# A mixture-of-experts kernel: three slots of routed weights in place of two, and raw weights that land inside a slot

## The chip, the cores and the metric

The kernel runs on one core of one Trainium2 chip. The metric is the device time of one execution in microseconds (us), lower is better. A core has TensorE (PE in the profile), VectorE (DVE), ScalarE (ACT), GpSimd (POOL) and SyncE (SP), each with its own queue of instructions; they run beside each other and are ordered by semaphores alone. DMAs are issued from the queues of SP, ACT and POOL.

## The reference

Two blocks follow each other, each behind a layernorm and each added to `x` with a `tanh` gate:

```python
x = x + tanh(g_xattn) * xattn(layernorm(x), fside, ctx)   # two int8-style linears per batch, silu(gate) * up between
x = x + tanh(g_ffn) * ffn(layernorm(x))

def ffn(x):                                   # 2048 tokens of 512, H = 352, 16 experts, TOP_K = 4
    scores = sigmoid(gate_w @ x) + gate_b
    weights, indices = top_k(scores, 4); weights = weights / weights.sum(-1)
    shared_out = (silu(x @ w1_shared) * (x @ w3_shared)) @ w2_shared
    h3 = silu((x @ w1_routed[e]) * (x @ w3_routed[e]))     # for every expert e
    routed_out = sum over the 4 chosen e of weight[e] * (h3 @ w2_routed[e])
    return shared_out + routed_out
```

An expert's weights are w1 and w3 (512 x 352 each) and w2 (352 x 512), all fp32. Nothing tells the size of an expert before the gate has run.

## The kernel before, in words

**Head.** The first block runs batch by batch, the shared expert in between, in an order written out by hand for each engine. POOL scatters each token's normalised row to DRAM (`dispatched`), once per chosen expert, so that an expert's tokens lie together. DVE then works out tables (`tables`, `more_tables`): at which tile each expert starts (`tab_start`), each tile's expert and slot (`tab_slot`), how many weights must be ready for a tile (`tab_need`), how many stores an expert's end stands for (`tab_stored`).

**Tile stage.** There are always 79 tiles of 128 tokens, each of one expert; what the experts don't fill is padding at the end. For tile t, SP loads `x_in`; PE transposes it (L1183), ACT rounds it to `xr_hi` (L1239), DVE takes the rest, `xr_lo` (L2115); PE multiplies it with w1 and w3, 24 matmuls in two halves (L724, semaphore `d_h`); ACT and DVE form the product and silu; PE transposes that (L732); ACT and DVE split it into `ht_hi` and `ht_lo`; PE multiplies with w2, 9 matmuls (L741, semaphore `d_y`), one step later; DVE scales by the routing weight into `y_out` (L2140); SP stores it to `expert_out` (L396). Step t of PE holds the first half of tile t's hidden matmuls, the transposes of tile t-1's product and of tile t+1's input, the second half, and the projection of tile t-1.

**Weights.** fp32 products are built from a rounded part (hi) and a rest (lo), so each expert's weights are split on POOL: a cast (L501, L517) and a subtract (L503, L519) for w1, w3 (`fill_half`) and w2 (`fill_out`). A ring of two slots holds hi and lo; one buffer, `raw13` and `raw2`, takes the weights as they come from DRAM. Fill 0 is the shared expert, fill n is routed expert n-1. `refill(n)` waits until the hidden matmuls of expert n-3 are done (`d_h` against `tab_start[n-2]`), splits w1 and w3 out of the raw buffer, issues their loads for the next fill (L477), waits for `d_y`, splits w2 and issues its load (L481, L483). ACT waits for `ready1` and `ready3` before it rounds the tile in front (L1583), and for `ready2` before `ht_hi` (L1576); thereby PE waits too. POOL's queue is in order: whatever stands behind a waiting fill waits with it.

**Tail.** POOL gathers: for each of the four choices k, sorted by expert, and each of the 16 token tiles, an indirect DMA adds rows of `expert_out` to `acc` (L685). Pass k waits until expert 12+k is stored (`y_stored` against `tab_stored`). Twelve gathers of pass 0 come ahead of the last fill (n = 16), four behind it, then passes 1 and 2. In pass 3 eight gathers add to `acc` and ACT stores those tiles; the last eight go to a buffer (`landing`, L700), DVE adds them (L2165) and SP stores them. The kernel ends when they and all tiles' stores have landed.

## Time and profile before

| | us |
|---|---|
| runs | 880.12, 881.11, 881.02 (median 881.02) |
| profiled execution, from its first to its last instruction | 879.3 |
| PE busy | 785.8 (89%) |
| POOL busy | 521.8 (59%) |
| DVE, ACT busy | 454.9 (52%), 301.6 (34%) |
| first hidden matmul of a routed tile | at 317.13 |
| granted TensorE clock, mean | 0.971 |

Of the profiled execution its span is the time that is printed. Busy shares are averages over three stages that follow each other (the head to 317 us, tiles, and gathers beside the last tiles), so they don't tell which engine sets the time in one of them; the chain of what ended last, and what each engine waited for, do.

### The profile page before, as it was taken

The page shows a single profiled execution, that of the slowest core. Times are in us where ns is not written, and L with a number is a line of the kernel's source. Part 1 is how long each engine was busy: PE and PEld are TensorE (multiplying, and loading weights), DVE is VectorE, ACT ScalarE, POOL GpSimd, SP SyncE. Part 2 cuts the span into 40 slices and gives each one's busy share as a digit, 9 for nine tenths or more (in the row PEclk, how much of TensorE's full clock was granted, in tenths as well). Part 3 has the DMA queues.
Part 4 walks back from the last instruction along what each step waited for, and adds up shares of the span by engine and source line. Part 5 has one row for each costly group of instructions (what it writes and reads, how often), then busy time and mean ns, then how long its engine had stood idle before and what let it go on. Part 6 is the DMA issues. An engine that isn't in the chain of part 4 may idle for free.

```text
span 879.3 us, 17127 instructions
## 1 busy us (share of the span) xinstructions
PE 785.8 (89%) x4685; PEld 701.8 (80%) x4694; DVE 454.9 (52%) x909; ACT 301.6 (34%) x586; POOL 521.8 (59%) x377
## 2 busy tenths in 40 slices
PE   4778779987797979999999999999899999999992
PEld 3655667766585869999999999998799999999991
DVE  5898788889866633333333333333333433333333
ACT  1537247367433222333233323332223332322220
POOL 1323567485756782250787653594981388878882
PEclk9898999999889999999999999999899999999997
DMA  8355483497123425252456445363563259779999
GB/s 302 113 200 192 154 317 142 164 372 289 62 84 147 173 83 177 85 171 74 147 185 195 129 136 183 97 204 114 167 216 130 73 182 221 179 157 221 216 211 322
DMA packets 68347, 153.56 MB, mean 175 GB/s; under 512 B 6720, under 2 KB 8768, under 8 KB 68320
## 3 DMA queue, kind: packets, MB, share of 16 engines
q0 software_dynamic: 23888, 70.86, 29.6%
q1 hardware_dynamic: 32768, 59.03, 19.9%
q10 hardware_dynamic: 11664, 23.33, 7.2%
q8 instruction: 15, 0.25, 0.1%
q14 instruction: 12, 0.10, 0.0%
HBM read 85.43 MB, written 67.76 MB: 174 GB/s over the span
## 4 chain that ended last, share of the span: by engine, by line
PE 48%; POOL 20%; DVE 16%; issue 6%; ACT 4%; DMA 2%; ACTq 1%; POOLq 1%; SPq 0%; DVEq 0%
PE bank L724 25%; PE bank L741 13%; POOL acc L685 9%; POOL ring_lo L503 4%; PE bank L1183 3%; PE bank L732 2%; PE bank L854 2%; DVE amax L1669 2%; POOL dispatched L562 2%; POOL ring_lo L519 2%; POOL ring_hi L501 2%; ACTq L1342 1%; PE bank L749 1%; DMA landing<-expert_out,out_row 1%; DMA wa<-in_fside_BxS2xS_dram 1%
## 5 line engine op out<-in xcount | busy, mean ns | idle before, releaser
L724 PE MATMUL bank<-ring_hi,xr_hi 128*128 x632 | 161.8, 337 | 9.0 <-DVE xr_lo L2115 9.0
L724 PE MATMUL bank<-ring_lo,xr_hi 128*128 x632 | 154.4, 326 | 0.0
L724 PE MATMUL bank<-ring_hi,xr_lo 128*128 x632 | 154.2, 325 | 0.0
L501 POOL CAST ring_hi<-raw 128x1408 fp32r<-128x1408 f32 x34 | 46.8, 1376 | 168.5 <-PE bank L724 150.3
L1239 ACT ACTIVATE ht_hi<-bank 128x384 fp32r<-128x384 f32 x95 | 46.6, 491 | 231.7 <-PE bank L732 227.8
L724 PEld LDWEIGHTS bank<-ring_hi,xr_hi 128*128 128x128 f32 x632 | 109.7, 190 | 16.8 <-issue 10.4
L2124 DVE TENSOR_TENSOR ht_lo<-bank,ht_hi 128x384 fp32r<-128x384 f32 x79 | 44.1, 558 | 151.5 <-ACT ht_hi L1239 151.4
L741 PE MATMUL bank<-ring_hi,ht_hi 112*128 (+3 forms) x285 | 114.8, 403 | 4.0 <-ACT spare L1334 2.7
L741 PE MATMUL bank<-ring_lo,ht_hi 112*128 (+3 forms) x285 | 112.5, 395 | 0.0
L724 PEld LDWEIGHTS bank<-ring_hi,xr_lo 128*128 128x128 f32 x632 | 112.1, 189 | 0.0
L724 PEld LDWEIGHTS bank<-ring_lo,xr_hi 128*128 128x128 f32 x632 | 112.0, 189 | 0.0
L741 PE MATMUL bank<-ring_hi,ht_lo 112*128 (+3 forms) x285 | 112.0, 393 | 0.0
L503 POOL TENSOR_TENSOR ring_lo<-raw,ring_hi 128x1408 fp32r<-128x1408 f32 x34 | 110.2, 3240 | 2.8
L2140 DVE TENSOR_SCALAR y_out<-bank,tile_weight 128x512 f32<-128x512 f32 x79 | 59.3, 751 | 99.8 <-PE bank L741 99.8
L685 POOL DMA_INDIRECT acc<-expert_out,out_row x56 | 86.8, 1550 | 19.8 <-issue 19.8
L2115 DVE TENSOR_TENSOR xr_lo<-bank,xr_hi 128x512 fp32r<-128x512 f32 x79 | 54.6, 691 | 64.9 <-ACT xr_hi L1239 64.4
L1239 ACT ACTIVATE xr_hi<-bank 128x512 fp32r<-128x512 f32 x79 | 47.2, 598 | 56.9 <-issue 37.5
L741 PEld LDWEIGHTS bank<-ring_hi,ht_hi 112*128 112x128 f32 (+1 forms) x285 | 53.5, 188 | 13.7 <-issue 5.1
L741 PEld LDWEIGHTS bank<-ring_hi,ht_lo 112*128 112x128 f32 (+1 forms) x285 | 53.5, 188 | 13.2
L741 PEld LDWEIGHTS bank<-ring_lo,ht_hi 112*128 112x128 f32 (+1 forms) x285 | 54.0, 189 | 8.6
L519 POOL TENSOR_TENSOR ring_lo<-raw,ring_hi 128x1536 fp32r<-128x1536 f32 x17 | 59.7, 3511 | 1.4
L545 POOL TENSOR_TENSOR wa<-wa,s_row 128x512 f32<-128x512 f32 x20 | 25.3, 1290 | 56.1 <-ACT s_row L1239 56.0
(233 smaller groups left out, 1331.5 us busy)
## 6 DMA issues: line engine op xcount, KB each, us to landing
raw<-in_L_ffn_w_routed_dram POOLq DMA_DIRECT2D x32, 704.0 KB, 5.5
x_in<-dispatched SPq DMA_DIRECT2D x79, 264.0 KB, 2.8
expert_out<-zero_rows ACTq DMA_DIRECT2D x9, 2304.0 KB, 14.7
expert_out<-y_out SPq DMA_DIRECT2D x79, 256.0 KB, 2.0
raw<-in_L_ffn_w_routed_dram POOLq DMA_DIRECT2D x16, 448.0 KB
dispatched<-zero_rows SPq DMA_DIRECT2D x1, 4224.0 KB, 29.3
acc<-in_x_dram SPq DMA_DIRECT2D x4, 1024.0 KB, 11.3
raw<-in_L_ffn_w_routed_dram POOLq DMA_DIRECT2D x16, 256.0 KB
```

The source lines that it names most:

```text
L501: g.tensor_copy(hi, raw13[:, :, m, :]).then_inc(s[rounded], 1)
L503: g.tensor_tensor(lo, raw13[:, :, m, :], hi.bitcast(F32), ALU.subtract).then_inc(s[ready], 1)
L519: g.tensor_tensor(ring2_lo[:, at2:at2 + W2], raw_2, ring2_hi[:, at2:at2 + W2].bitcast(F32), ALU.subtract).then_inc(s["ready2"], 1)
L545: g.tensor_tensor(part, part, s_row_of(b, L)[:, :].unsqueeze(1).to_broadcast([P, rows, wide[L]]), ALU.mult).then_inc(s[f"ws_ready{L}"], 1)
L685: g.indirect_dma_start(out=acc_tile(t), out_offset=None, in_=expert_out, in_offset=bass.IndirectOffsetOnAxis(ap=out_row[:, j:j + 1], axis= ...
L724: last = mm(outs[m], half[:, c * P:(c + 1) * P], ring13(w, slot_at, c, m), start=(c == 0 and half is x_hi and w is ring13_hi), stop=(c == ...
L741: last = mm(into[:, :], half[0:size, c * P:(c + 1) * P], ring2(w, slot_at, c), start=(n == 0), stop=(n == 8))
L1183: last = transpose(bank[2 + k][:, c * P:(c + 1) * P], x_in[k][:, c * P:(c + 1) * P], ident[:, :])
L1239: return nc.scalar.activation(out, in_, ACT.Copy)
L2115: v.tensor_tensor(xr_lo[k][:, :], bank[2 + k][:, :], xr_hi[k][:, :].bitcast(F32), ALU.subtract).then_inc(s["xr_lo_s"], 1)
L2124: v.tensor_tensor(ht_lo[1 - k][:, :], bank[6][:, 0:len(HC) * P], ht_hi[1 - k][:, :].bitcast(F32), ALU.subtract).then_inc(s["d_lo"], 1)
L2140: v.tensor_scalar(y_out[1 - k][:, :], bank[7][:, :], tile_weight[:, bass.ds(t - 1, 1)], None, ALU.mult).then_inc(s["d_y_e"], 1)
```

## The change

Three slots of the ring lie behind each other in memory, each with hi13, lo13, hi2 and lo2 of one expert. The separate raw buffers go: the weights of an expert land in its slot's lo parts, the cast writes hi, and the subtract writes lo over its own input. So a load can't be issued before the slot is free: w1 and w3 after `d_h` of the expert that held it, w2 after its `d_y` (`reload`), and `split_in_place` stands right behind `reload` on POOL. Fill n now takes the slot of fill n-3 (`tab_start[n - SLOTS]`). Until the tiles start, slot 2 serves as raw buffer for the shared and the first routed expert; `load_second` is put ahead of the scatters of batch 2, `load_third` behind the wait for the first tile's input. Fill 16's load is issued ahead of the gathers, its split stands behind four of them instead of twelve. w2 is loaded by one DMA of three chunks of 128 rows (the first two overlap the next by 16 rows, which no matmul reads) instead of two DMAs, so a memset of 0 at the start goes. `tab_slot` holds the offset of the slot, worked out by four DVE instructions instead of two, and PE uses it without a multiplication. Buffers that lay elsewhere move; the diff shows the core of it.

```diff
--- before.py
+++ after.py
@@ -58,6 +58,8 @@
     REGION = P + TOK
     W13 = KC * 2 * H
     W2 = len(HC) * D
+    SLOTS = 3
+    SLOT = 2 * (W13 + W2)
     ROW = D + NE
     LINEARS = {1: KC, 2: I // P}
     SCATTERS = ROWS * TOPK
...
@@ -108,12 +114,23 @@
 
         acc = sb("acc", [P, TT * D], F32)
         ring_at = place[0]
-        ring13_hi = sb("ring13_hi", [P, 2 * W13], F32R)
-        ring13_lo = sb("ring13_lo", [P, 2 * W13], F32R)
-        ring2_hi = sb("ring2_hi", [P, 2 * W2], F32R)
-        ring2_lo = sb("ring2_lo", [P, 2 * W2], F32R)
-        raw13 = sb("raw13", [P, KC, 2, H], F32)
-        raw2 = sb("raw2", [P, len(HC), D], F32)
+        place[0] += SLOTS * SLOT * 4
+        slots_end = place[0]
+        in_slot = {"hi13": 0, "lo13": W13, "hi2": 2 * W13, "lo2": 2 * W13 + W2}
+
+        def slot_place(n, part):
+            return ring_at + (n * SLOT + in_slot[part]) * 4
+
+        ring13_hi, ring13_lo, ring2_hi, ring2_lo = (
+            sb(name, [P, (SLOTS - 1) * SLOT + width], F32R, at=slot_place(0, part))
+            for name, part, width in (("ring13_hi", "hi13", W13), ("ring13_lo", "lo13", W13),
+                                      ("ring2_hi", "hi2", W2), ("ring2_lo", "lo2", W2)))
+        raw_slot = [(sb(f"raw_slot13_{n}", [P, KC, 2, H], F32, at=slot_place(n, "lo13")),
+                     sb(f"raw_slot2_{n}", [P, len(HC), D], F32, at=slot_place(n, "lo2")))
+                    for n in range(SLOTS)]
+        raw13 = sb("raw13", [P, KC, 2, H], F32, at=slot_place(2, "hi13"))
+        raw2 = sb("raw2", [P, len(HC), D], F32, at=slot_place(2, "lo13"))
+        second = slot_place(2, "lo13") + W2 * 4
 
...
@@ -144,12 +161,10 @@
         ht_lo = [sb(f"ht_lo{i}", [P, len(HC) * P], F32R) for i in range(2)]
 
 
-        slot1 = [ring_at + W13 * 4, ring_at + 3 * W13 * 4, ring_at + (4 * W13 + W2) * 4,
-                 ring_at + (4 * W13 + 3 * W2) * 4]
-        xa1 = sb("xa1", [P, ROWS, D], F32, at=slot1[0])
-        wscale1 = sb("wscale1", [P, D], F32, at=slot1[0] + ROWS * D * 4)
-        wa1 = sb("wa1", [P, ROWS, D], F32, at=slot1[1])
-        s_row1 = sb("s_row1", [P, D], F32, at=slot1[1] + ROWS * D * 4)
+        xa1 = sb("xa1", [P, ROWS, D], F32, at=slot_place(1, "hi13"))
+        wscale1 = sb("wscale1", [P, D], F32, at=slot_place(1, "hi13") + ROWS * D * 4)
+        wa1 = sb("wa1", [P, ROWS, D], F32, at=slot_place(1, "lo13"))
+        s_row1 = sb("s_row1", [P, D], F32, at=slot_place(1, "lo13") + ROWS * D * 4)
         assert ROWS * D * 4 + D * 4 <= W13 * 4 and ROWS * D * 2 <= W2 * 4
...
@@ -472,69 +487,50 @@
             g.iota(next_row[:, :], [[REGION, NE]], base=P, channel_multiplier=0,
                    allow_small_or_imprecise_dtypes=True).then_inc(s["consts"], 1)
 
-            def load_hidden(m, w):
-
-                pool.dma_start(raw13[:, :, m, :], w.rearrange("(c p) h -> p c h", p=P)).then_inc(
+            def load_hidden(raw, m, w):
+
+                pool.dma_start(raw[:, :, m, :], w.rearrange("(c p) h -> p c h", p=P)).then_inc(
                     s[("raw1_in", "raw3_in")[m]], 16)
 
-            def load_out(w2):
-                pool.dma_start(raw2[0:HSTEP, 0:2, :], w2[0:2 * HSTEP, :].rearrange(
-                    "(c p) n -> p c n", c=2)).then_inc(s["raw2_in"], 16)
-                pool.dma_start(raw2[:, 2, :], w2[2 * HSTEP:H, :]).then_inc(s["raw2_in"], 16)
-
-            def load_routed(e):
-
-                def part(which):
-                    w = {1: w1_routed, 3: w3_routed, 2: w2_routed}[which]
-                    w = w[bass.ds(e, 1)].rearrange("a d h -> (a d) h")
-                    load_out(w) if which == 2 else load_hidden(which // 2, w)
-                return part
-
-            def fill_half(n, slot, m, load_next):
-
-                hi, lo = (ring[:, slot * W13:(slot + 1) * W13].rearrange(
+            def load_out(raw, w2):
+                pool.dma_start(raw[:, :, :], w2).then_inc(s["raw2_in"], 16)
+
+            def routed(w, e):
+                return w[bass.ds(e, 1)].rearrange("a d h -> (a d) h")
+
+            def routed_out(e):
+                return w2_chunks[bass.ds(e, 1)].rearrange("a p c n -> (a p) c n")
+
+            def split_half(n, slot, m, raw):
+
+                hi, lo = (ring[:, slot * SLOT:slot * SLOT + W13].rearrange(
                     "p (c m h) -> p c m h", c=KC, m=2)[:, :, m, :]
                     for ring in (ring13_hi, ring13_lo))
                 rounded, ready = (("hi1", "ready1"), ("hi3", "ready3"))[m]
                 pool.wait_ge(s[("raw1_in", "raw3_in")[m]], 16 * n + 16)
                 wait_alone()
-                g.tensor_copy(hi, raw13[:, :, m, :]).then_inc(s[rounded], 1)
+                g.tensor_copy(hi, raw[:, :, m, :]).then_inc(s[rounded], 1)
                 pool.wait_ge(s[rounded], n + 1)
-                g.tensor_tensor(lo, raw13[:, :, m, :], hi.bitcast(F32),
+                g.tensor_tensor(lo, raw[:, :, m, :], hi.bitcast(F32),
                                 ALU.subtract).then_inc(s[ready], 1)
-                pool.wait_ge(s[ready], n + 1)
-                wait_alone()
-                if load_next:
-                    load_next((1, 3)[m])
-
-            def fill_out(n, slot, free2, load_next):
-
-                raw_2 = raw2[:, :, :].rearrange("p c n -> p (c n)")
-                at2 = slot * W2
-                pool.wait_ge(s["raw2_in"], 32 * n + 32)
-                free2()
+
+            def split_out(n, slot, raw):
+
+                raw_2 = raw[:, :, :].rearrange("p c n -> p (c n)")
+                at2 = slot * SLOT
+                pool.wait_ge(s["raw2_in"], 16 * n + 16)
                 wait_alone()
                 g.tensor_copy(ring2_hi[:, at2:at2 + W2], raw_2).then_inc(s["hi2"], 1)
                 pool.wait_ge(s["hi2"], n + 1)
                 g.tensor_tensor(ring2_lo[:, at2:at2 + W2], raw_2,
                                 ring2_hi[:, at2:at2 + W2].bitcast(F32),
                                 ALU.subtract).then_inc(s["ready2"], 1)
-                pool.wait_ge(s["ready2"], n + 1)
-                wait_alone()
-                load_next(2)
-
-            def fill(n, slot, free13, free2, load_next):
-
-                free13()
-                wait_alone()
+
+            def split_in_place(n, slot):
+
                 for m in range(2):
-                    fill_half(n, slot, m, None)
-                load_next(1)
-                load_next(3)
-                fill_out(n, slot, free2, load_next)
-
-            def free():
-                pass
+                    split_half(n, slot, m, raw_slot[slot][0])
+                split_out(n, slot, raw_slot[slot][1])
 
             def smoothed_weights(b, L, n):
 
@@ -565,26 +561,51 @@
                     in_=xn2_row(b, j // TOPK), in_offset=None).then_inc(s["scattered"], 16)
 
             def load_shared():
-                load_hidden(0, w1_shared)
-                load_hidden(1, w3_shared)
-                load_out(w2_shared)
+                load_hidden(raw13, 0, w1_shared)
+                load_hidden(raw13, 1, w3_shared)
+                load_out(raw2, w2_shared_chunks)
 
             def fill_shared(part):
                 if part < 2:
                     if part == 0:
                         pool.wait_ge(s["a_ready"], 2 * ROWS)
-                    fill_half(0, 0, part, load_routed(0))
+                    split_half(0, 0, part, raw13)
+                    pool.wait_ge(s[("ready1", "ready3")[part]], 1)
+                    wait_alone()
+                    load_hidden(raw13, part, routed((w1_routed, w3_routed)[part], 0))
                 else:
-                    fill_out(0, 0, free, load_routed(0))
+                    split_out(0, 0, raw2)
+                    pool.wait_ge(s["ready2"], 1)
+                    wait_alone()
+                    load_out(raw2, routed_out(0))
 
             def fill_first(part):
                 if part < 2:
                     if part == 0:
                         pool.wait_ge(s["mm_e1"], B * ROWS)
-                    fill_half(1, 1, part, load_routed(1))
+                    split_half(1, 1, part, raw13)
                 else:
-                    fill_out(1, 1, lambda: pool.wait_ge(s["scattered"], 16 * SCATTERS * 2),
-                             load_routed(1))
+                    pool.wait_ge(s["scattered"], 16 * SCATTERS * 2)
+                    split_out(1, 1, raw2)
+
+            def load_second():
+
+                pool.wait_ge(s["ready2"], 2)
+                pool.wait_ge(s["x1_done"], B * ROWS)
+                wait_alone()
+                load_hidden(raw_slot[2][0], 0, routed(w1_routed, 1))
+                load_hidden(raw_slot[2][0], 1, routed(w3_routed, 1))
+                load_out(raw_slot[2][1], routed_out(1))
+
+            def load_third():
+
+                pool.wait_ge(s["sh_h"], TT)
+                wait_alone()
+                load_hidden(raw_slot[0][0], 0, routed(w1_routed, 2))
+                load_hidden(raw_slot[0][0], 1, routed(w3_routed, 2))
+                pool.wait_ge(s["sh_y"], TT)
+                wait_alone()
+                load_out(raw_slot[0][1], routed_out(2))
 
             for r in range(4):
                 smoothed_weights(0, 1, r)
@@ -633,6 +654,7 @@
             fill_first(2)
             for r in range(4):
                 residual(3, r)
+            load_second()
             for j in range(16):
                 scatter(2, j)
             shared_added(7)
@@ -652,21 +674,28 @@
             shared_added(15)
 
             pool.wait_ge(tile_in[0], 16)
-            fill(2, 0, lambda: pool.wait_ge(s["sh_h"], TT), lambda: pool.wait_ge(s["sh_y"], TT),
-                 load_routed(2))
+            load_third()
+            split_in_place(2, 2)
+            split_in_place(3, 0)
             pool.wait_ge(s["tables_ready"], 1)
 
-            def refill(n, slot, load_next):
-
-                first = pool.value_load(tab_start[0:1, bass.ds(n - 2, 1)], min_val=1,
+            def reload(n, slot):
+
+                first = pool.value_load(tab_start[0:1, bass.ds(n - SLOTS, 1)], min_val=1,
                                         max_val=TILES)
-                fill(n, slot, lambda: pool.wait_ge(s["d_h"], first),
-                     lambda: pool.wait_ge(s["d_y"], first), load_next)
-
-            with pool.Fori(3, NE - 1, 2) as n:
-                refill(n, 1, load_routed(n))
-                refill(n + 1, 0, load_routed(n + 1))
-            refill(NE - 1, 1, load_routed(NE - 1))
+                pool.wait_ge(s["d_h"], first)
+                wait_alone()
+                load_hidden(raw_slot[slot][0], 0, routed(w1_routed, n - 1))
+                load_hidden(raw_slot[slot][0], 1, routed(w3_routed, n - 1))
+                pool.wait_ge(s["d_y"], first)
+                wait_alone()
+                load_out(raw_slot[slot][1], routed_out(n - 1))
+
+            with pool.Fori(4, NE - 2, 3) as n:
+                for later, slot in enumerate((1, 2, 0)):
+                    reload(n + later, slot)
+                    split_in_place(n + later, slot)
+            reload(NE, 1)
 
             def add_rows(k, tiles=range(TT)):
 
@@ -689,9 +718,9 @@
 
             pool.wait_ge(s["out_rows_known"], 1)
             pool.wait_ge(s["sh_added"], TT)
-            add_rows(0, range(TT - ROWS))
-            refill(NE, 0, lambda which: None)
-            add_rows(0, range(TT - ROWS, TT))
+            add_rows(0, range(ROWS))
+            split_in_place(NE, 1)
+            add_rows(0, range(ROWS, TT))
             for k in range(1, TOPK - 1):
                 add_rows(k)
             add_rows(TOPK - 1, range(TT // 2))
@@ -1190,14 +1219,14 @@
                 nc.tensor.reg_load(held[k], tab_slot[0:1, bass.ds(t, 1)])
 
             def slot_of(k):
-                return pe.snap(held[k], min_val=0, max_val=1)
+                return pe.snap(held[k], min_val=0, max_val=(SLOTS - 1) * SLOT)
 
             def tile_step(t, k):
 
                 fixed = isinstance(t, int)
                 slot_at = None
                 if not fixed or t < TILES:
-                    slot_at = slot_of(k) * W13
+                    slot_at = slot_of(k)
                     pe.wait_ge(s["xr_lo_s"], t + 1)
                     if not fixed or t >= 2:
                         pe.wait_ge(s["d_prod"], t - 1)
@@ -1218,7 +1247,7 @@
                     pe.wait_ge(s["d_lo"], t)
                     if not fixed or t >= 2:
                         pe.wait_ge(s["d_y_e"], t - 1)
-                    project(ht_hi[1 - k], ht_lo[1 - k], slot * W2, bank[7]).then_inc(s["d_y"], 1)
+                    project(ht_hi[1 - k], ht_lo[1 - k], slot, bank[7]).then_inc(s["d_y"], 1)
                 if not fixed or t + 1 < TILES:
                     fetch_slot(t + 1, 1 - k)
 
@@ -1891,8 +1920,12 @@
                 link(v.tensor_reduce(tile_base[:, :], begun[:, :, :], AX.X, ALU.max))
                 link(v.tensor_scalar(tab_need[:, :], tile_expert[:, :], 1.0, None, ALU.add))
                 link(v.tensor_scalar(tab_expert[:, :], tile_expert[:, :], 1.0, None, ALU.subtract))
-                link(v.tensor_copy(tab_slot[:, :], tile_expert[:, :]))
-                link(v.tensor_scalar(tab_slot[:, :], tab_slot[:, :], 1, None, ALU.bitwise_and))
+                link(v.tensor_scalar(tab_slot[:, :], tile_expert[:, :], 11.0, None, ALU.mult))
+                link(v.tensor_scalar(tab_slot[:, :], tab_slot[:, :], 5, None,
+                                     ALU.arith_shift_right))
+                link(v.scalar_tensor_tensor(tab_slot[:, :], tab_slot[:, :], -float(SLOTS),
+                                            tile_expert[:, :], ALU.mult, ALU.add))
+                link(v.tensor_scalar(tab_slot[:, :], tab_slot[:, :], float(SLOT), None, ALU.mult))
 
                 link(v.tensor_scalar(last_tile[:, :], next_row[0:1, NE - 1:NE], float(P), None,
                                      ALU.subtract))

```

## Rows read from the trace of the kernel before

**Rows 1.** The span and the number of instructions, from the page.
```profile
span 879.3 us, 17127 instructions
```

**Rows 2.** The chain that ended last: start us, us, what.
```profile
690.87 1.95 PE bank L724 x12
...
840.57 1.55 POOL acc L685
...
864.24 7.97 DMA landing<-expert_out,out_row
```

**Rows 3.** The same chain between 343 and 533 us.
```profile
343.41 1.95 PE bank L724 x12
...
532.50 1.95 PE bank L724 x12
```

**Rows 4.** PE in time: start, us, line, out<-in, count [idle before <-releaser].
```profile
613.15 0.40 PE L741 MATMUL bank<-ring_hi,ht_lo 128*128 x1
616.11 0.95 PE L724 MATMUL bank<-ring_hi,xr_hi 128*128 x2 [2.56 <-DVE xr_lo L2115]
```

**Rows 5.** ACT in order of time, around the same stretch.
```profile
602.43 0.49 ACT L1239 ACTIVATE ht_hi<-bank 128x384 fp32r<-128x384 f32 x1 [2.91 <-PE bank L732]
...
614.64 0.60 ACT L1239 ACTIVATE xr_hi<-bank 128x512 fp32r<-128x512 f32 x1 [4.97 <-POOL ring_lo L503]
...
633.54 0.60 ACT L1239 ACTIVATE xr_hi<-bank 128x512 fp32r<-128x512 f32 x1 [6.09 <-POOL ring_lo L503]
...
645.99 0.49 ACT L1239 ACTIVATE ht_hi<-bank 128x384 fp32r<-128x384 f32 x1 [2.90 <-PE bank L732]
```

**Rows 6.** One stretch: busy us of each engine, clock, DMA share, GB/s.
```profile
602.00:646.00 44.00, 37.77 (x206) 34.86 (x205) 12.55 (x25) 10.04 (x21) 36.55 (x22) 0.92 0.50 158
```

**Rows 7.** POOL in order of time: fill 11 and the start of fill 12.
```profile
604.98 1.35 POOL L501 CAST ring_hi<-raw 128x1408 fp32r<-128x1408 f32 x1 [9.53 <-PE bank L724]
...
611.27 3.21 POOL L503 TENSOR_TENSOR ring_lo<-raw,ring_hi 128x1408 fp32r<-128x1408 f32 x1
...
622.43 0.68 POOL L481 DMA_DIRECT2D raw<-in_L_ffn_w_routed_dram  x1 [0.68 <-POOL ring_lo L519]
...
623.92 1.35 POOL L501 CAST ring_hi<-raw 128x1408 fp32r<-128x1408 f32 x1 [0.24 <-issue]
```

**Rows 8.** DMAs: count, KB, median us to landing (second row: 773 to 840 us).
```profile
raw<-in_L_ffn_w_routed_dram POOLq DMA_DIRECT2D x32, 704.0 KB, 5.5
...
expert_out<-y_out SPq DMA_DIRECT2D x10, 256.0 KB, 5.5
```

**Rows 9.** POOL by group: count, busy us, mean ns, idle before.
```profile
L503 POOL TENSOR_TENSOR ring_lo<-raw,ring_hi 128x1408 fp32r<-128x1408 f32 x34 | 110.2, 3240 | 2.8
...
L519 POOL TENSOR_TENSOR ring_lo<-raw,ring_hi 128x1536 fp32r<-128x1536 f32 x17 | 59.7, 3511 | 1.4
...
L545 POOL TENSOR_TENSOR wa<-wa,s_row 128x512 f32<-128x512 f32 x20 | 25.3, 1290 | 56.1 <-ACT s_row L1239 56.0
```

**Rows 10.** POOL in order of time: first gathers, last fill, next gather.
```profile
734.69 1.68 POOL L685 DMA_INDIRECT acc<-expert_out,out_row  x1 [1.28 <-issue]
...
756.08 1.94 POOL L501 CAST ring_hi<-raw 128x1408 fp32r<-128x1408 f32 x1
...
768.26 3.52 POOL L519 TENSOR_TENSOR ring_lo<-raw,ring_hi 128x1536 fp32r<-128x1536 f32 x1
773.80 1.56 POOL L685 DMA_INDIRECT acc<-expert_out,out_row  x1 [2.02 <-issue]
```

**Rows 11.** SP's queue in order of time: the store of tile 72.
```profile
827.20 0.35 SPq L396 DMA_DIRECT2D expert_out<-y_out  x1
```

**Rows 12.** DVE and POOL in order of time, as the tiles start.
```profile
319.48 1.89 DVE L2151 TENSOR_TENSOR out_row_f<-row_all,out_row_f 128x64 f32<-128x64 f32 x1
...
317.20 4.09 POOL L503 TENSOR_TENSOR ring_lo<-raw,ring_hi 128x1408 fp32r<-128x1408 f32 x1
```

**Rows 13.** POOL in order of time: the first scatter of batch 3.
```profile
286.18 0.98 POOL L562 DMA_INDIRECT dispatched<-xn_last,row_u  x1 [5.20 <-DVE row_u L1854]
```

59 lines of the change are left out of this document (32 added, 27 removed).

## The prediction, made before the change was built

> **What bounds the kernel now.** I read the views in this order. The span is 879.3 us [rows 1]. The chain that ended last shows who sets the end: from some 690 us on it is POOL's, over the weight splits and the gathers, to the last gather at 864.24, which takes 7.97 us to land. The end comes 38.7 us after the first gather of the last pass, at 840.57 [rows 2]. PE has stopped by then, with some 10 us to spare.
>
> Between 343 and 602 us the chain is PE alone: the hidden matmuls of a tile start at 343.41, and those of 28 tiles later at 532.50 [rows 3], 6.753 us a tile. No fill holds PE there. Then it idles 2.56 us for xr_lo [rows 4]; on ACT, xr_hi had waited 4.97 us for POOL's ring_lo, and 6.09 us once more at 633.54 [rows 5]. The clock falls too: granted 0.92 of full speed from 602 to 646 us [rows 6], so a part of it ran at 1.2 GHz in place of 2.4. ACT's ht_hi goes from 602.43 to 645.99 in five tiles [rows 5]: 43.56 - 5 x 6.753 = 9.8 us lost.
>
> Which tiles? The reference's gate, counted on the given inputs, gives the 16 experts 8 8 3 2 5 4 6 2 5 1 2 9 2 3 6 7 tiles (73; tiles 73 to 78 are padding). The stalls stand at tiles 44 and 46, behind experts of one and two tiles. Fill n (expert n-1) can't start before fill n-2's expert is done, and costs POOL 19.0 us back to back (604.98 to 623.92) [rows 7].
>
> **The change, step by step.** D(t) is the end of tile t's projection. D(42) is 613.15 + 0.40 = 613.55 [rows 4], and tile t+2's hidden matmuls start 0.2 us ahead of D(t) when nothing is late. Fill 11, which waits for 43 tiles' hidden matmuls, casts at 604.98 [rows 7]: D(42) - 8.6.
>
> *A fill now.* A load can start only when the slot is free, w2's only at D. If POOL has been waiting for PE (the usual case), w1 and w3 are issued 8.6 us ahead of D and land in 5.5 us [rows 8], in time. At D come 0.6 us for the wait and the address (0.68 ahead of the old issue [rows 7]) and 0.7 us for one w2 DMA in place of two: the first cast is at D + 1.3. The hidden halves are ready 9.5 us later (604.98 to 614.48 [rows 7]), w2 5.6 us after that, 15.1 in all. If POOL is late, it issues and waits for w1, 5.9 us: 21.0 us a fill in place of 19.0.
>
> *In place.* No row subtracts 1408 columns in place. Subtracts and products of 128x512 in place take 1.29 us, the two wide subtracts 3.24 and 3.51 [rows 9]. The line through the wide ones has 2.12 ns a column and would give 1.34 at 512: no penalty, -0.05. Scaling 1.29 by the columns gives 3.55, +0.3 each, +1.0 a fill. I take 0, nearer by the slope, with these as bounds.
>
> *Does a tile still wait?* Fill 10 waits for D(35) = 613.55 - 7 x 6.753 = 566.3; cast 567.6, end 582.7. Fill 11 finds its slot free and takes 21.0: 603.7. Fill 12, the worst, waits for D(42) = 613.55; cast 614.9, hidden halves ready 624.4. PE started 1.6 us after the second half (614.48 to 616.11 [rows 4]), so 626.0. Tile 46 is due at 613.35 + 2 x 6.753 = 626.9: in time by 0.9 us. The others have more: expert 10's halves are ready at 598.1 for 613.4, expert 12's at 646 for 687.7. So the 9.8 us go from PE.
>
> *The last fills.* Tile 54's hidden matmuls start at 690.87 [rows 2], so D(54) is 704.5 and becomes 694.7. Fill 15 waits for it, casts at 696.0, ends at 711.1. Three loads for fill 16 (3.5 us) and the two value loads (1.28 us of idle time ahead of the first gather [rows 10]) put the first gather at 715.9; the fourth is under way at 722.4. Split 16 takes 15.7 us as now (756.08 to 771.78 [rows 10]) and ends at 738.1; the next gather is 2.0 us on: 740.1. From there 12 + 16 + 16 = 44 gathers of 1.855 us, 81.6, lead to the last pass: POOL is there at 821.7, 18.9 us earlier.
>
> *What is late next.* The last pass needs the store of tile 72, the last real one. It was issued at 827.20 [rows 11]; with PE 9.8 earlier, 817.4. Stores beside gathers take 5.5 us to land [rows 8]: 822.9, and 0.3 us for the gather behind the wait make 823.2. This is later than 821.7, so this wait, slack by some 8 us today, sets the pass. Behind it on POOL stand only the last 16 gathers, and ACT and SP wait there for their rows.
>
> *The start of the tiles.* DVE's op at 319.48 on 64 columns took 1.89 us and ended with POOL's subtract, which ran from 317.20 to 321.29 [rows 12]; xr_lo of tile 1 stood behind it, and PE idled for that 1.21 us. Now POOL issues three loads first, casts near 319.2, and the DVE op has to outlast this cast only: xr_lo at some 321.6 for 322.07. I take -0.5; bounds -1.2 (the whole idle time) and +1.0 (2.2 MB of weights now move beside the first x_in loads).
> The Trainium skill (SBUF — State Buffer, SBUF: two separate sides) says that VectorE and GpSimd share a pair of ports which one instruction locks for its whole length, also when a VectorE op with two SBUF inputs meets a GpSimd op that reads SBUF. By that rule, the trace agrees (1.89 us), the term is a gain; without it it would be nothing.
>
> *Ahead of the tiles.* The three loads that stood behind fill_first move ahead of scatter(2). POOL issues them in 2.9 us; the scatters and the three adds behind them end that much later, but scatter(3) waits for DVE until 286.18 with 5.20 us idle [rows 13]. That is the cover; without it 2.9 us would count. Two more table instructions on DVE (0.2 us each) end near 298, while SP waits for the last scatter until 311. The memset taken out lies ahead of idle time on POOL. All nothing.
>
> **Sum.** The last pass moves from 840.57 to 823.2 - 0.5 = 822.7: -17.9 us, with the 38.7 us behind it kept. Span 879.3 - 17.9 = 861.4. The profiled span lies 1.7 us under the median of the runs, 881.0; I carry that over: **863.1 us**.
>
> **Rivals.**
> 1. *Fill 12 is still late.* The load is no longer hidden when POOL is late, and D, not d_h, opens the split. With +0.7 us in place and 1 us more of waits, tile 46 starts near 1 us late, and the clock makes it more (2.56 us idle went with 4.3 lost): 2 to 4 us back, 866. For it: only 0.9 us to spare. Against: the other fills have 10 us and more. Chance 0.15.
> The Trainium skill (DMA: Bandwidth & Descriptors, Rules for kernel authors) wants a DMA issued early and its wait late, to cover the fixed cost; it speaks against this change. The trace shows that cover today (19.0 us a fill); the rule alone gives +2.0 us on fills 11 and 13, for which no tile waits.
> 2. *The head gets slower.* The 2.2 MB moved collide with scatters or x_in, 1 to 5 us: 866. Against: the 5.20 us of idle time. Chance 0.09.
> 3. *The stalls stay* (the change doesn't do what it says). The store of tile 72 lands at 832.7, the pass starts at 833.0: -7.6 us, 873.4. Against: the slot of fill 12 comes free one expert earlier. Chance 0.06.
> 4. *The store lands early*, in 3.5 us, and POOL sets the pass at 821.2: 861.6. Chance 0.09.
> 5. *Slower: the subtracts in place.* With c us more a fill, fills 10 and 11 push fill 12, tile 46 stalls by 2.67c - 6.2, and the last two fills add 2c: POOL reaches the last pass at 821.2 + 4.67c - 6.2. It passes 840.57 from c = 5.5 on, 1.8 us more a subtract; doubled (c = 9.9) it is about 861.2, 20.6 us later, 901.6. Against: rows 9. Chance 0.05, and 0.02 for about no change.
>
> **Chances and range.** The forecast has 0.54, its own range 861.5 to 865. With rivals 1, 2 and 4 this is 0.87 between 859.5 and 869; the bounds of the head (-1.2, +1.0) make it 859 to 869.5. About 0.2% (1.8 us) can be told from no change: faster 0.92 (forecast and rivals 1 to 4, less their own errors), same 0.03, slower 0.05.
>
> **What would show it.** Right: no PE idle ahead of tiles 44 and 46, clock 1.00 there; subtracts of some 3.24 us; four gathers from near 715, and POOL idle for y_stored ahead of the last pass near 822. Wrong: ACT's xr_hi waiting for ring_lo; subtracts beyond 3.6 us; tile 0 starting later than now; gathers that follow each other without a gap into the last pass (rival 4).

## The result, and the profile after

The changed kernel takes **868.66 us** (median of four runs, 867.21 to 870.06) beside 881.07 for the kernel before on the same chip: a ratio of 0.9864, interval 0.9842 to 0.9886. That is 12.4 us less, where the prediction had 17.9; 868.66 lies inside the range of 859 to 869.5, near its upper end, and 5.6 us over the forecast; it is outside the narrower 861.5 to 865 that the forecast had for itself.

The page of the changed kernel: span, busy time, and the chain that ended last.

```profile
span 868.0 us, 17034 instructions
PE 789.0 (91%) x4685; PEld 707.1 (81%) x4694; DVE 456.2 (53%) x911; ACT 302.5 (35%) x586; POOL 510.5 (59%) x359
PE 71%; DVE 16%; ACT 4%; issue 2%; DMA 2%; POOL 2%; ACTq 1%; SPq 0%; DVEq 0%
```

Before, the chain was POOL's from 690 us on [rows 2]; now POOL has 2% of it and PE 71%, nearly to the end. The printed time is the span and 1.6 us more (868.0 and 869.65 for this one), so the profiled execution is itself 1.0 us slower than the median. The 1.7 us that the prediction carried over from its span to the median is nearly the same difference.

**The stalls.** PE between 605 and 650 us, where it had been held at tiles 44 and 46. The columns are the stretch, its length, busy us (and instructions) of PE, PEld, DVE, ACT and POOL, the granted clock, the DMA share and GB/s.

```profile
605.00:650.00 45.00, 45.00 (x270) 42.10 (x269) 17.05 (x34) 13.87 (x27) 30.37 (x19) 1.00 0.55 176
```

PE works for 45.00 of 45.00 us at a granted clock of 1.00 (2.4 GHz), against 37.77 of 44.00 at 0.92 [rows 6]. No idle time of PE is left from tile 2 to tile 77. Fill 12, the one for tile 46, on POOL in order of time:

```profile
609.09 1.53 POOL L492 DMA_DIRECT2D raw_slot<-in_L_ffn_w_routed_dram  x2 [3.87 <-PE bank L753]
617.89 0.75 POOL L496 DMA_DIRECT2D raw_slot<-in_L_ffn_w_routed_dram  x1 [7.26 <-PE bank L770]
618.63 1.37 POOL L512 CAST ring_hi<-raw_slot 128x1408 fp32r<-128x1408 f32 x1
620.09 3.22 POOL L514 TENSOR_TENSOR ring_lo<-raw_slot,ring_hi 128x1408 fp32r<-128x1408 f32 x1
623.25 1.36 POOL L512 CAST ring_hi<-raw_slot 128x1408 fp32r<-128x1408 f32 x1
624.70 3.22 POOL L514 TENSOR_TENSOR ring_lo<-raw_slot,ring_hi 128x1408 fp32r<-128x1408 f32 x1
...
629.40 3.52 POOL L525 TENSOR_TENSOR ring_lo<-raw_slot,ring_hi 128x1536 fp32r<-128x1536 f32 x1
```

The loads go out as the old tenant of the slot lets it go (w1 and w3 behind L753, w2 behind L770), the hidden halves are ready at 627.92, and ACT and PE take them over with almost nothing to spare:

```profile
628.09 0.60 ACT L1268 ACTIVATE xr_hi<-bank 128x512 fp32r<-128x512 f32 x1 [1.23 <-POOL ring_lo L514]
```

```profile
630.34 0.40 PE L770 MATMUL bank<-ring_hi,ht_lo 128*128 x1
630.58 0.48 PE L753 MATMUL bank<-ring_hi,xr_hi 128*128 x2
```

ACT waits 1.23 us for the last subtract (6.09 before [rows 5]), and tile 46's hidden matmuls follow the projection ahead of them without a gap. PE had started 1.6 us after ready halves before, so 629.5 would have been possible: about 1.0 us of margin, where 0.9 was predicted.

**In place.** POOL by group, count, busy us, mean ns and idle time:

```profile
L514 POOL TENSOR_TENSOR ring_lo<-raw_slot,ring_hi 128x1408 fp32r<-128x1408 f32 x30 | 96.6, 3222 | 2.5
...
L525 POOL TENSOR_TENSOR ring_lo<-raw_slot,ring_hi 128x1536 fp32r<-128x1536 f32 x15 | 52.6, 3509 | 1.2
L512 POOL CAST ring_hi<-raw_slot 128x1408 fp32r<-128x1408 f32 x30 | 41.8, 1393 | 12.3 <-DMA raw_slot<-in_L_ffn_w_routed_dram 12.3
```

3222 ns for 3240 [rows 9]: the subtract over its own input costs nothing. The last number is the price of the hidden load: four fills that found POOL late waited 12.3 us together for DRAM, the longest 3.49. No tile waited for one of them.

**The last pass.** POOL and SP's queue in order of time around its first gather:

```profile
818.00 1.55 POOL L714 DMA_INDIRECT acc<-expert_out,out_row  x1 [0.30 <-issue]
827.71 1.55 POOL L714 DMA_INDIRECT acc<-expert_out,out_row  x1 [8.16 <-issue]
```

```profile
821.19 0.36 SPq L412 DMA_DIRECT2D expert_out<-y_out  x1
```

POOL is there at 819.55 and waits 8.16 us. The store of tile 72 went out at 821.19 (827.20 before [rows 11]), 6.0 us earlier and not 10.3 as predicted.

**Where it went.** DVE and POOL as the tiles start, and PE there:

```profile
318.88 2.26 DVE L2180 TENSOR_TENSOR shifted<-onehot_all,row_base 128x1024 f32<-128x1024 f32 x1
...
322.69 3.05 DVE L2185 CAST out_row<-out_row_f 128x64 uint32<-128x64 f32 x1
325.66 0.68 DVE L2148 TENSOR_TENSOR xr_lo<-bank,xr_hi 128x512 fp32r<-128x512 f32 x1
```

```profile
318.32 1.60 POOL L492 DMA_DIRECT2D raw_slot<-in_L_ffn_w_routed_dram  x2
319.90 0.76 POOL L496 DMA_DIRECT2D raw_slot<-in_L_ffn_w_routed_dram  x1
320.64 1.71 POOL L512 CAST ring_hi<-raw_slot 128x1408 fp32r<-128x1408 f32 x1
322.44 3.24 POOL L514 TENSOR_TENSOR ring_lo<-raw_slot,ring_hi 128x1408 fp32r<-128x1408 f32 x1
```

```profile
319.04 0.59 PE L753 MATMUL bank<-ring_hi,xr_hi 128*128 x2 [1.58 <-DVE xr_lo L2148]
...
326.47 0.58 PE L753 MATMUL bank<-ring_hi,xr_hi 128*128 x2 [2.84 <-DVE xr_lo L2148]
```

DVE's chain to `out_row` did not get through before POOL's subtract. Its last op, a cast of 64 columns, starts at 322.69, 0.25 us behind the subtract, and ends with it; xr_lo of tile 1 stands behind it and PE idles 2.84 us, for 1.21 before. From tile 0 to tile 1 it is 7.43 us, for 5.78.

**The tail.** DVE's last ops, and the slices of the last 14 us (the digits are tenths of the DMA engines' time, 0.35 us a slice):

```profile
857.44 0.75 DVE L2173 TENSOR_SCALAR y_out<-bank,tile_weight 128x512 f32<-128x512 f32 x1 [2.64 <-PE bank L770]
858.11 4.89 DVE L2198 TENSOR_TENSOR acc<-acc,landing 128x512 f32<-128x512 f32 x8
```

```profile
DMA  8399999999999999999999999999999999999300
GB/s 339 117 339 421 380 380 375 375 375 375 392 363 398 363 386 404 386 339 410 375 386 375 375 375 392 357 410 381 392 369 392 369 392 375 386 375 374 129 0 0
```

The eight adds stand behind y_out of padding tile 78 and no longer wait for landings, as three of them had before. And from 855 us to 1 us before the end the DMA engines are full, at some 380 GB/s. The end comes 40.3 us behind the first gather of the last pass, for 38.7 [rows 2].

### The profile page after: what moved, and what is told of

It is laid out like the page before. It is cut to its first block, busy times and chain, and to the rows that moved or that the text cites. A ratio compares the mean times of both kernels' runs of the same rounds, so it can differ in the third digit from the quotient of the medians.

```text
span 868.0 us, 17034 instructions
## 1 busy us (share of the span) xinstructions
PE 789.0 (91%) x4685; PEld 707.1 (81%) x4694; DVE 456.2 (53%) x911; ACT 302.5 (35%) x586; POOL 510.5 (59%) x359
## 4 chain that ended last, share of the span: by engine, by line
PE 71%; DVE 16%; ACT 4%; issue 2%; DMA 2%; POOL 2%; ACTq 1%; SPq 0%; DVEq 0%
PE bank L753 38%; PE bank L770 20%; PE bank L1212 4%; PE bank L761 3%; DVE amax L1698 2%; POOL dispatched L558 2%; PE bank L883 2%; ACTq L1371 1%; PE bank L778 1%; DMA wa<-in_fside_BxS2xS_dram 1%; DVE weight L1839 1%; PE bank L901 1%; DVE row_max L1742 1%; DVE q_scale L1730 1%; DVE xa L1739 1%
## 5 line engine op out<-in xcount | busy, mean ns | idle before, releaser
L753 PE MATMUL bank<-ring_hi,xr_hi 128*128 x632 | 160.2, 334 | 4.4 <-DVE xr_lo L2148 4.4
L753 PE MATMUL bank<-ring_hi,xr_lo 128*128 x632 | 154.1, 325 | 0.0
L753 PE MATMUL bank<-ring_lo,xr_hi 128*128 x632 | 153.2, 323 | 0.0
L770 PE MATMUL bank<-ring_hi,ht_hi 112*128 (+3 forms) x285 | 114.7, 403 | 4.4 <-ACT spare L1363 3.0
L753 PEld LDWEIGHTS bank<-ring_hi,xr_hi 128*128 128x128 f32 x632 | 108.5, 189 | 12.0 <-issue 4.9
L770 PE MATMUL bank<-ring_lo,ht_hi 112*128 (+3 forms) x285 | 112.9, 396 | 0.0
L770 PE MATMUL bank<-ring_hi,ht_lo 112*128 (+3 forms) x285 | 112.8, 396 | 0.0
L753 PEld LDWEIGHTS bank<-ring_lo,xr_hi 128*128 128x128 f32 x632 | 110.1, 188 | 0.0
L753 PEld LDWEIGHTS bank<-ring_hi,xr_lo 128*128 128x128 f32 x632 | 109.7, 188 | 0.0
L514 POOL TENSOR_TENSOR ring_lo<-raw_slot,ring_hi 128x1408 fp32r<-128x1408 f32 x30 | 96.6, 3222 | 2.5
L492 POOL DMA_DIRECT2D raw_slot<-in_L_ffn_w_routed_dram x30 | 23.1, 774 | 98.1 <-PE bank L753 97.6
L770 PEld LDWEIGHTS bank<-ring_hi,ht_hi 112*128 112x128 f32 (+1 forms) x285 | 53.6, 188 | 14.0 <-issue 5.3
L770 PEld LDWEIGHTS bank<-ring_hi,ht_lo 112*128 112x128 f32 (+1 forms) x285 | 53.7, 188 | 13.1
L770 PEld LDWEIGHTS bank<-ring_lo,ht_hi 112*128 112x128 f32 (+1 forms) x285 | 54.1, 190 | 8.5
L1621 ACT ACTIVATE h<-h 128x352 f32<-128x352 f32 x79 | 39.4, 499 | 49.7 <-DVE h L2164 49.7
```

What stands on the lines that cost most here:

```text
L514: g.tensor_tensor(lo, raw[:, :, m, :], hi.bitcast(F32), ALU.subtract).then_inc(s[ready], 1)
L753: last = mm(outs[m], half[:, c * P:(c + 1) * P], ring13(w, slot_at, c, m), start=(c == 0 and half is x_hi and w is ring13_hi), stop=(c == ...
L770: last = mm(into[:, :], half[0:size, c * P:(c + 1) * P], ring2(w, slot_at, c), start=(n == 0), stop=(n == 8))
L1621: nc.scalar.activation(h3[k][:, :], h1[k][:, :], ACT.Silu).then_inc(s["d_act"], 1)
```

## The experiments

The theory after the result: (1) DVE and POOL lock each other out at the start of the tiles, (2) a store opens the last pass, (3) DVE's adds or the bytes of the last stores set what comes behind it. Each median is of runs beside the kernel before on the same chip, and the brackets hold the ratio to it with its interval; the changed kernel again and the three variants of the start ran on one chip, the rest on another, so between these groups the ratios compare and not the medians. "Pass to end" is from the last pass's first gather to the end of the span, "tile 0" the first hidden matmul of a routed tile.

**The changed kernel again**, as a base for the others.

> The changed kernel unchanged, beside the three runs that follow. Both theories: 868 to 869 us, span some 1.2 us less. Its trace also tells how much of the later start of tile 0 (319.0 us for 317.1 in the first profile) comes back: if it belongs to the change, tile 0 starts at 318.5 or later again; if it was a matter of that execution, it starts anywhere from 316.5 to 319.

868.8 us (0.9869, interval 0.9847 to 0.9891). Tile 0 at 315.81, 3.2 us earlier than in the first profile, with nothing changed. PE idles 2.83 us ahead of tile 1 again, and here its clock also falls just behind that:

```profile
325.00:335.00 10.00, 10.00 (x55) 9.48 (x54) 2.71 (x6) 2.55 (x5) 9.84 (x5) 0.84 0.26 79
```

The columns are as above; a granted clock of 0.84 means that 3.2 of the ten us ran at the lower level (1.2 GHz), which costs 1.6 us. Of the six profiles whose tiles start as in the changed kernel, four have such a stretch of 3.2 to 3.4 us behind tile 1; the first profile has none (granted 1.00 there).

**The start of the tiles, three ways.** The wait for `out_row` ahead of the first split on POOL:

```diff
             load_third()
+            pool.wait_ge(s["out_rows_known"], 1)
             split_in_place(2, 2)
```

> The changed kernel, with one wait more on POOL: for out_rows_known ahead of the first in-place split, behind the loads. Theory (the cast of out_row on DVE, 3.05 us for 0.20, is held up by POOL's subtract beside it, and with it xr_lo of tile 1): the cast takes 0.2 us, PE's 2.84 us of idle time ahead of tile 1 shrink to about 1 us, and since PE's chain now sets the end, the whole is 1.5 to 2 us faster. Rival (tile 1 is late because 2.2 MB of weights move beside its input): the cast and the idle time stay, 0 us.

The same line ahead of `load_third()`:

> The same wait, ahead of the loads of load_third. Theory: the product ahead of the cast (2.26 us for 1.23 while POOL issued its loads) is no longer slowed either, PE does not idle ahead of tile 1, 2.8 us faster than the changed kernel (about 866). Rival that only the split matters: as with the wait behind the loads, 1.5 to 2 us. Rival that x_in is late: here too the loads come later, so 2.8 us as well, which the run before tells apart.

Without a wait, `load_second()` moved from ahead of the scatters of batch 2 to behind them:

> The changed kernel with load_second behind the scatters and adds of batch 2, where POOL idled 3.4 us, instead of ahead of them. Theory A (the loads ahead of the scatters delay the added shared rows, which ACT and PE wait for, and so the rows of batch 3 by 1 to 1.3 us): the scatters of batch 3 start 1 us earlier, 1 us faster. Theory B (that delay was a matter of the execution): 0 us. If the load issue does not fit into the idle time it costs up to 1 us.

Measured: 863.84 (0.9828, 0.9804 to 0.9852), **863.06** (0.9808, 0.9792 to 0.9825) and 865.9 us (0.9837, 0.982 to 0.9854), against 868.8. The second in its trace, DVE and then POOL:

```profile
314.17 1.22 DVE L2181 TENSOR_TENSOR shifted<-onehot_all,row_base 128x1024 f32<-128x1024 f32 x1
...
316.94 0.20 DVE L2186 CAST out_row<-out_row_f 128x64 uint32<-128x64 f32 x1
317.73 0.69 DVE L2149 TENSOR_TENSOR xr_lo<-bank,xr_hi 128x512 fp32r<-128x512 f32 x1 [0.59 <-ACT xr_hi L1269]
```

```profile
317.70 1.59 POOL L492 DMA_DIRECT2D raw_slot<-in_L_ffn_w_routed_dram  x2 [4.11 <-DMA x_in<-dispatched]
```

The cast takes 0.20 us, `shifted` 1.22, and PE never idles behind tile 0; POOL's 4.11 us of waiting cost nothing. From tile 0 to the end it is 546.4 us, for 549.0 in the first profile of the changed kernel and 550.7 in the base's, which has the stretch at 1.2 GHz besides. None of the five profiles with the wait has such a stretch. So the lock-out costs 2.6 us by its idle time and up to 4.3 with the clock; the rest of the 5.7 us between the medians isn't shown (tile 0 itself is 1.5 us earlier in this profile than in the base's, which the edit doesn't touch).

The first variant tells more. Its loads stand beside `shifted` as in the changed kernel, and only the split behind them waits. POOL and DVE in its trace:

```profile
313.95 1.59 POOL L492 DMA_DIRECT2D raw_slot<-in_L_ffn_w_routed_dram  x2
```

```profile
314.49 1.21 DVE L2181 TENSOR_TENSOR shifted<-onehot_all,row_base 128x1024 f32<-128x1024 f32 x1
```

`shifted` takes 1.21 us, and the cast 0.20, so it isn't the issuing of loads that makes `shifted` 2.26 us long in the changed kernel; that goes with the split right behind them. How isn't shown, as POOL's cast is recorded only from 320.64 on, when `shifted` would have been done. Here PE waits 1.51 us for `x_in` of tile 2 beside the 2.2 MB of weights. In the third variant the cast is held as before (3.09 us), but starts earlier, so that PE idles only 1.18 us; its stretch of 3.4 us at 1.2 GHz lies over tile 0. Theory 1 is shown: with the lock-out gone, PE's idle time is gone.

**The same wait in the kernel before**:

> The kernel before, with the one wait added: POOL waits for out_rows_known ahead of fill 2. Theory (POOL's ops lock DVE out as the tiles start): the DVE subtract of 64 columns takes 0.2 us for 1.89, PE doesn't idle 1.21 us ahead of tile 1, and as every later fill is paced by PE, the end comes about 1.2 us sooner; that is near what can be told apart, the trace decides. It also gives one more profile of the kernel before's head: the start of tile 0, 317.1 us in its first profile, tells how far single executions differ there (the changed kernel: 319.0 and 315.8).

880.65 us for 880.62 (0.9993, 0.9978 to 1.0008): nothing, where about 1.2 us were expected. The op held there, a subtract of 64 columns, takes 0.23 us for 1.89, and PE no longer idles ahead of tile 1, but the end was POOL's, and PE's time was slack. The same lock-out became costly only when the change had put PE on the path.

**The third slot closed again**: the changed kernel, with fill n waiting for the expert of fill n-2.

```diff
-                first = pool.value_load(tab_start[0:1, bass.ds(n - SLOTS, 1)], min_val=1,
+                first = pool.value_load(tab_start[0:1, bass.ds(n - 2, 1)], min_val=1,
```

> The changed kernel, but reload n waits for the end of expert n-3 (tab_start[n-2]) as with two slots, so the third slot stays unused in time while the loads still stand right ahead of the splits. Theory (what takes the stalls off PE is the third slot): PE stalls at tile 44 by about 12 us, at 46 by 7, and at the tiles behind the experts of 2 tiles by 6 each, with the clock some 40 us slower than the changed kernel, about 908. Rival (splitting in place and the order of POOL's work would do without the third slot): within 5 us of the changed kernel.

918.64 us (1.0439, 1.0407 to 1.0471; two runs). ACT's waits for the weights here (us in total, times, longest):

```profile
ACT xr_hi L1268 <- POOL ring_lo L514: 50.3, 7, 14.6
```

The kernel before had 13.9 us in ten such waits, the changed one 2.1 in three. So the third slot takes the stalls away, and the buffer given up for it matters: landing in the slot with only two of them is 50 us slower than the changed kernel and 38 slower than the kernel before, 10 more than I had expected. The change is a trade, of the separate landing buffer for a third slot.

**The last split behind twelve gathers again**:

```diff
-            add_rows(0, range(ROWS))
+            add_rows(0, range(TT - ROWS))
```

> The change with the last fill back behind twelve gathers of the first pass, where the kernel before has it (one part undone). POOL stood idle 8.16 us ahead of the last pass in the changed kernel, waiting for the store of tile 72, and the order of its work before that moves only what is done when. Theory A (the place of this split is worth nothing, as the prediction's steps (c) and (d) have it: a store opens the last pass): 868.7 us, ratio to the changed kernel within 0.2%. Rival B (the fill 15 us later starves the last expert's tiles): a PE stall near 745 us and 870 us or more.

869.19 us (0.9875, 0.9846 to 0.9904), like the changed kernel's. POOL waits 8.27 us ahead of the last pass, for 8.16. The place of the split is worth nothing now, as theory 2 has it; no tile waits either.

**The adds ahead of the last y_out.** DVE does its eight adds before y_out of tile 78, and SP stores that tile behind the outputs.

> The changed kernel with DVE's eight adds of landed rows ahead of y_out of the last padding tile, and SP's stores of them ahead of that tile's store. Theory (PE sets the end through tile 78: the adds wait behind y_out of tile 78 at 857.4 though their rows have landed by 855): the adds start at about 854.8 and end at 859.7 for 863.0, 3 us faster than the changed kernel. Rival (the gathers behind the store of tile 72 set the end, as the prediction had it): the adds are late anyway, 0 us.

868.75 us (0.9876, 0.9856 to 0.9896): no gain, where 3 us were expected. That theory fell. Its last ops, and the slices from 852.0 us to its end (0.36 us each):

```profile
853.15 4.89 DVE L2202 TENSOR_TENSOR acc<-acc,landing 128x512 f32<-128x512 f32 x8
```

```profile
DMA  8429999999999999999999999999999999999400
GB/s 273 182 74 353 387 404 358 381 381 381 375 398 370 381 376 364 387 387 387 370 376 375 376 364 381 398 375 376 381 370 404 364 398 364 421 370 381 154 0 0
```

The adds are 5.0 us earlier than in the first profile (3.5 than in the base's), yet from 853 us the engines are full at the same 380 GB/s and the end stays: 40.4 us behind the pass. Sixteen output stores of 256 KB are 4.19 MB, 11.0 us at 380 GB/s. What starts first among them doesn't matter.

**The shared adds between the scatters**, so that in the head, too, none of POOL's runs of three adds meets the routing chain on DVE; with the wait ahead of the loads, and with `load_second` moved to the start of the tiles.

```diff
-            load_second()
-            for j in range(16):
+            for j in range(6):
                 scatter(2, j)
             shared_added(7)
+            for j in range(6, 12):
+                scatter(2, j)
...
+            pool.wait_ge(s["out_rows_known"], 1)
+            load_second()
+            split_in_place(2, 2)
             load_third()
-            split_in_place(2, 2)
```

> The changed kernel with the wait for out_rows_known ahead of the loads, and POOL's three adds of shared rows, which stood together ahead of the scatters of batch 3, put between scatters; load_second is moved to where the tiles start. Theory (an op of DVE's routing chain is locked out by these adds for 3 to 4.5 us in every trace, before and after): the longest such op takes 1 us or less, tile 0 starts some 3.5 us sooner than in its nearest kin, 3 to 4 us faster than the 863.1 of the wait alone. Rival (the routing chain isn't what tile 0 waits for, but PE's shared tiles): 0 us.

861.88 us (0.9787, 0.9767 to 0.9806). By the medians this can't be told from 863.06 (0.9808), where 3 to 4 us were expected. The traces can tell: from DVE's first op on the scores of batch 3 to tile 0 it is 39.6 to 39.9 us in the three profiles with this edit, and 42.6 to 42.7 in the eight with the changed kernel's head. So 2.8 us are gained there, and in this profile they don't show in the end because that op itself comes at 275.88, 4.1 us later than with the wait alone, a spread that the head has without any edit (271.75 to 276.42). In the changed kernel DVE's `weight` product of 64 columns took 4.28 us beside POOL's three adds,

```profile
279.92 4.28 DVE L1839 TENSOR_TENSOR weight<-weight,taken 128x64 f32<-128x64 f32 x1
```

```profile
280.35 3.75 POOL L552 TENSOR_TENSOR acc<-spare,acc 128x512 f32<-128x512 f32 x3
```

and here it takes 0.23. A part is lost again: another op, `begun`, now takes 3.29 us for 1.47, beside one add and a scatter, and from the first scatter of batch 3 to tile 0 it is 32.6 us, for 31.6. How much of the 2.8 us is the adds' and how much the moved loads' wasn't tried apart; in the third variant of the start the moved loads alone gave 1.0.

**All three edits at once**, then the base with **the first eight output stores issued early**, and **everything**. The early stores:

```diff
+                if t in (TILES - 4, TILES - 3):
+                    for i in range((t - TILES + 4) * 4, (t - TILES + 4) * 4 + 4):
+                        sp.wait_ge(tile_gathered[i], 16 * TOPK)
+                        sp.dma_start(out_rows[i], acc_tile(i)).then_inc(s["out_stored"], 16)
...
-            for t in range(TT // 2):
-                act.wait_ge(tile_gathered[t], 16 * TOPK)
-                act.dma_start(out_rows[t], acc_tile(t)).then_inc(s["out_stored"], 16)
```

> The wait ahead of the loads, the shared adds spread between the scatters and VectorE's eight last adds put ahead of the last y_out, all at once. Theory A (in the last 14 us the DMA engines are full: sixteen output stores of 256 KB, 4.2 MB at the 370 to 390 GB/s that the slices from 852 us show, take 11 us whatever starts first, so the adds' place is worth nothing): as without the moved adds, 861.9 us. Rival B (adds ahead gives its 3 us only once the start is earlier): 859 us.

> The changed kernel with the eight output stores of the first half (2.1 MB) no longer issued by ScalarE after its last tile (853.75 us) but by SP, four behind the store of tile 75 (about 841 us) and four behind that of tile 76 (about 848 us); their last gathers have landed by then. Theory A (the last 14 us are bound by the bytes of the sixteen output stores): eight of them leave that stretch, and what is left is VectorE's adds at 858.1, a store every 0.6 us and a landing of 3 us: end near 866, 2 us less, 866.5 us by the median, and the GB/s of the last slices are lower. Rival B (the DMA engines are full from the last pass on, so that it is a sum of bytes that ends at pass + 40.3 us): the landing gathers come later by what the stores took, 868.7 us. Rival C (the y stores of tiles 77 and 78 queue behind them on SP and hold y_out back): 870 us.

> Everything together: the wait ahead of the loads, the spread shared adds, VectorE's last adds ahead of the last y_out, and the first half's output stores issued early by SP. Theory A (bytes of the last 14 us): with eight stores out of that stretch the adds' earlier place becomes worth its 4 us less the landings' delay: 857.5 us, between 855.5 and 859.5. Rival B (all DMA work from the last pass on is one sum): 861.9 us.

861.25 us (0.9794, 0.9766 to 0.9821), 867.23 (0.9852, 0.9825 to 0.988) and **858.57** (0.9752, 0.9726 to 0.9778). Pass to end is 40.3 to 40.6 us in eight of the nine profiles whose stores stand as in the changed kernel, the adds ahead or behind (41.5 in the first variant of the start; the two-slot gate, where POOL doesn't wait ahead of the pass, is left out); it is 39.0 with the early stores and 38.1 with the adds ahead as well. By the medians on one chip, 861.25 and 858.57 differ by 2.7 us. The early stores alone, at 867.23, lie between the 866.5 and the 868.7 of the two theories and can't be told from the base (0.9869) by the medians. DVE in the last kernel:

```profile
849.43 4.89 DVE L2210 TENSOR_TENSOR acc<-acc,landing 128x512 f32<-128x512 f32 x8
...
854.24 0.74 DVE L2186 TENSOR_SCALAR y_out<-bank,tile_weight 128x512 f32<-128x512 f32 x1
```

and its slices from 848 to 861 us (0.33 us each):

```profile
DMA  9999999999999999999999999999996432110000
```

The engines are full still, now at some 400 GB/s, but until 858 only. So the bytes of the output stores bound the last stretch, and moving half of them into time that the DMA engines still had is what helps. (The edit also takes eight issues from ACT's queue to SP's, which wasn't tried by itself.) It doesn't give the whole 5.5 us that 2.1 MB take at 380 GB/s, because the stretch that they move into isn't empty: the landing gathers of that stretch now take 7.1 us to land (median), for 4.0 in the changed kernel. The kernel with everything beats both kernels, by 2.5% and by 1.2%.

## Why the prediction was right or wrong

The predicted span was 861.4 us; the profiled one is 868.0. The 6.6 us, by the steps:

| step | predicted | measured | us |
|---|---|---|---|
| stalls of PE | -9.8 | all gone | 0 |
| start of the tiles | -0.5 | +1.65 (7.43 for 5.78) | +2.15 |
| head, from the scores of batch 3 to tile 0 | 0 | 42.6 for 41.2 | +1.4 |
| head, up to there | 0 | 276.42 for 275.89 | +0.5 |
| rest to the store of tile 72 | | | +0.25 |
| from that store to the pass | 5.8 | 6.5 | +0.7 |
| pass to end | 38.7 | 40.3 | +1.6 |

*The stalls: right*, in place and size, and so was the margin of tile 46. Rival 1 (fill 12 late) and rival 3 (stalls stay) are out; rival 5 needed 1.8 us more a subtract, and there is none.

*What is late next: right.* The store of tile 72 opens the last pass and POOL waits. My path for POOL was much too long, which cost nothing: with PE 4.3 us later than I had it, POOL would have been there at 826.0 by my sum, and came at 819.55. A fill takes 14.3 us and not 15.1 (618.63 to 632.92: there is no wait between its parts now), the three loads and the first gather behind them 2.6 us and not 4.8, and the gather behind the last split follows in 0.16 us and not in 2.0. This is also why rival 4 (POOL sets the pass) was far off.

*The start of the tiles: wrong, and the largest term that the change itself makes.* I had DVE's four ops meet POOL's cast only, since POOL issues three loads first. But `shifted`, the first of them, took 2.26 us and not 1.23, and did so in every profile in which the split stands right behind the loads (1.97 to 2.34). Without that the last one would have started near 321.65, 0.8 us ahead of POOL's subtract (322.44); so it started 0.25 us behind it, and was held for the subtract's whole length. The step treated the lock-out as a wait of known length; its length depends on which instruction comes first, and here 1 us of another op decided it. The bound of +1.0 was too near as well: the row of before showed only part of a subtract (1.89 us), a whole one was possible.

The Trainium skill (SBUF — State Buffer, SBUF: two separate sides) calls the pair of ports that the two engines share an exclusive lock and not a division of bandwidth: who is first keeps it for its whole instruction. The traces agree (a cast of 0.20 us takes 3.05 beside a subtract of 3.24). The prediction had the rule, and got the sign wrong because it guessed the order of the two. The same section of the Trainium skill ties a hold to VectorE's 2-port modes or its ops with two SBUF inputs; the held cast has one input, and no run here shows in which mode it ran.

*"Ahead of the tiles: all nothing": wrong by 1.4 us.* Tile 0 alone doesn't tell: eight profiles with the changed kernel's instructions ahead of it have it at 314.33 to 319.04, the kernel before and its variant at 317.13 and 317.99. But this spread lies in the early head. DVE's first op on the scores of batch 3, before:

```profile
275.89 0.20 DVE L1776 TENSOR_SCALAR score<-score 128x64 f32<-128x64 f32 x1 [2.95 <-ACT score L1315]
...
277.54 3.49 DVE L1786 CAST top_at<-top_at 128x16 f32<-128x16 uint32 x1
```

and after:

```profile
276.42 0.20 DVE L1805 TENSOR_SCALAR score<-score 128x64 f32<-128x64 f32 x1 [2.95 <-ACT score L1344]
```

From there to tile 0 it is 41.2 us in both profiles of the old head and 42.6 to 42.7 in all eight of the changed one. So 1.4 of the 1.9 us belong to the change and 0.5 to this execution. The prediction had seen that `load_second` makes POOL's three adds later, and took the 5.20 us that POOL waits for DVE behind them as the cover. The adds are themselves what holds DVE there: one op of its chain for 3.49 us before, another for 4.28 now (4.45 in the base's profile). From the scores to the first scatter of batch 3 it is 11.1 us for 10.3 (11.3 in the base's). With `load_second` behind the adds (the third variant) the whole stretch is 41.6: 1.0 of the 1.4 us is gone. What makes the remaining 0.4 isn't shown. Rival 2 (the head gets slower) is thus in part what happened, though not by the collision of transfers that it named.

*"The 38.7 us behind the pass kept": wrong.* The number was one of the old kernel, in which the pass began 22.9 us ahead of the last y_out (863.46) and now begins 29.7 ahead: more loads and stores of tiles lie beside the gathers, and at the end everything waits for sixteen output stores on full DMA engines. The early stores made the stretch 1.3 to 2.4 us shorter, which shows that the output stores bound its end. That the tiles' own transfers beside the gathers made it longer than 38.7 is argued and wasn't tried by itself. The profiles go the same way: 36.7 us where the last y_out comes 19.5 us behind the start of the pass (the two-slot gate), 38.7 and 39.2 at 22.9 and 22.8 (the kernel before and its variant), 40.3 at 29.7.

The median is 5.6 us over the forecast, 1.0 less than the profiled execution. Four steps missed in the same direction, the start of the tiles (2.15), the pass to the end (1.6), the head (1.4) and the store's landing (0.7). Nothing cancelled them, and the time stayed in the range by 0.8 us only, because the range was drawn wider than the forecast's own to hold the rivals too.
